# Two-layer graph attention kernel: order of the opening's transposes, splits and first row maxima

## What was changed

On ScalarE, relu and copy of the first transposes (`relu_h0(0)`) go ahead of the split of W0, and the high split of weight v goes behind both `scale_hw`; `relu_h0(1)` comes between these two. On VectorE the split of hT0 goes ahead of the low split of W0, and the low split of weight k ahead of `mask_alpha(0)`; in the first step alone, the first row maximum goes ahead of the second masking. On TensorE the transposes of pair 0 go ahead of M's third chunk instead of its fourth. No operation is added, removed or resized.

```diff
@@ ScalarE
+            relu_h0(0)
             split_hi_weight(W0)
-            relu_h0(0)
             for r in range(C):
                 m_row(r)
...
             exp_alpha(0)
+            scale_hw(0, 0)
             relu_h0(1)
-            scale_hw(0, 0)
+            scale_hw(0, 1)
             split_hi_weight(WV)
-            scale_hw(0, 1)
             split_hi_weight(WO)
@@ VectorE
             masks(0, 0)
+            split_h0(0)
             split_lo_weight(W0)
-            split_h0(0)
             for r in range(C):
                 m_row(r)
...
             split_lo_weight(WQ)
+            split_lo_weight(WK)
             mask_alpha(0)
-            split_lo_weight(WK)
             alpha_sums(0)
...
                 mask_scores(g, parity, 0)
-                mask_scores(g, parity, 1)
-                row_max(g, 0)
+                if prev:
+                    mask_scores(g, parity, 1)
+                    row_max(g, 0)
+                else:
+                    row_max(g, 0)
+                    mask_scores(g, parity, 1)
                 row_max(g, 1)
@@ TensorE
             for c in range(C):
-                if c == C - 1:
+                if c == C - 2:
                     pe.wait_ge(ident_ready, 1)
                     transpose_x0(0, True)
```

## The program it belongs to

```python
h = relu(layernorm(x))
q, k, o = h @ wq, h @ wk, h @ weight
alpha = softmax(relu(q @ k.T) * (adj != 0), axis=1)
x = x + alpha @ o
h = relu(layernorm(x))
q, k, v = heads(h @ Wq + bq), heads(h @ Wk + bk), heads(h @ Wv + bv)   # 16 heads of 32
s = where(adj == 0, -inf, q @ k.T * scale)
x = x + merge(softmax(s) @ v) @ Wo + bo
```

## The kernel as it stood

| | us |
|---|---|
| median of 3 runs (lowest to highest) | 1547.61 (1547.59 to 1548.6) |
| the profiled execution's own time | 1545.11 |
| its span | 1543.2 |
| PE busy | 1534.4 (99%) |
| DVE busy | 1079.5 (70%) |
| ACT busy | 901.5 (58%) |
| granted TensorE clock, mean | 1.0 |

### Its profile

One profiled execution on the slowest core, in us unless ns is written; L12 is line 12 of the kernel. 1 busy time (PEld: TensorE's weight loads), 2 busy tenths in 40 slices (PEclk: granted clock), 3 DMA queues, 4 the chain that ended last, 5 costly groups with the idle time before them and its releaser, 6 DMA issues.

```text
span 1543.2 us, 35448 instructions
## 1 busy us (share of the span) xinstructions
PE 1534.4 (99%) x13220; PEld 1347.3 (87%) x13220; DVE 1079.5 (70%) x2187; ACT 901.5 (58%) x3147; POOL 120.9 (8%) x103
## 2 busy tenths in 40 slices
PE   9999999999999999999999999999999999999998
PEld 5898888998888988889988889888898888898887
DVE  5777677676776776766767767677667677676765
ACT  4565565565555655655656656556555565565566
POOL 0000000000000000000000000000000000000000
PEclk9999999999999999999999999999999999999999
DMA  6100010000000000000000000001000010001000
GB/s 216 44 21 22 27 34 34 20 20 27 34 34 25 18 32 27 34 34 20 20 27 34 34 20 20 34 27 34 34 20 20 27 34 34 20 20 34 28 16 28
DMA packets 40389, 49.84 MB, mean 32 GB/s; under 512 B 3888, under 2 KB 20272, under 8 KB 40368
## 3 DMA queue, kind: packets, MB, share of 16 engines
q1 hardware_dynamic: 38640, 49.29, 9.2%
q10 hardware_dynamic: 1728, 0.27, 0.1%
HBM read 32.77 MB, written 16.78 MB: 32 GB/s over the span
## 4 chain that ended last, share of the span: by engine, by line
PE 97%; ACT 1%; DVE 1%; DMA 1%; SPq 0%; issue 0%; DVEq 0%
PE banks L731 12%; PE banks L732 12%; PE banks L733 12%; PE banks L720 11%; PE banks L721 11%; PE banks L719 11%; PE banks L881 8%; PE banks L853 5%; PE banks L892 4%; PE banks L784 4%; PE banks L799 4%; PE banks L743 4%; DMA xs<-in_L_gnn_weight 1%; ACT probs L387 0%; DVE w_lo L609 0%
## 5 line engine op out<-in xcount | busy, mean ns | idle before, releaser
L387 ACT ACTIVATE probs<-probs,nmax 128x128 f32<-128x128 f32 x1024 | 396.6, 394 | 3.2 <-DVE nmax L576 3.1
L570 DVE SCALAR_TENSOR_TENSOR probs<-banks,mask_add 128x512 f32<-128x512 f32 x256 | 170.3, 686 | 106.7 <-PE banks L881 55.9
L387 ACT ACTIVATION_READ_ACCUMULATOR probs<-probs,nmax 128x1 f32 x1024 | 197.1, 193 | 0.0
L396 ACT ACTIVATE probsT<-banks 128x512 f32<-128x512 f32 x256 | 145.0, 595 | 80.6 <-PE banks L881 78.8
L584 DVE TENSOR_TENSOR probs<-probs,rsums 128x512 f32<-128x512 f32 x256 | 179.4, 701 | 8.7
L576 DVE TENSOR_REDUCE nmax<-probs 128x4 f32<-128x512 f32 x256 | 171.0, 679 | 0.0
L378 ACT ACTIVATE qT<-banks,bq 128x256 f32<-128x256 f32 x128 | 60.7, 475 | 172.5 <-PE banks L733 172.5
L293 POOL TENSOR_TENSOR rstd<-var_eps,minus_half 128x2 f32<-128x2 f32 x64 | 44.6, 696 | 1374.6 <-DVE var_eps L494 1374.6
L881 PE MATMUL banks<-ident,probs 128*128 128x128 f32 x1024 | 151.8, 276 | 0.3 <-DVE probs L584 0.3
L731 PE MATMUL banks<-hT_hi,wq_hi 128*128 128x256 f32 x512 | 149.7, 292 | 0.0
L731 PE MATMUL banks<-hT_hi,m_hi 128*128 128x256 f32 x512 | 147.2, 288 | 1.0 <-DVE m_lo L614 1.0
(11 more groups left out here) (97 smaller groups left out, 3773.6 us busy)
## 6 DMA issues: line engine op xcount, KB each, us to landing
x_in_sb<-in_x SPq DMA_DIRECT2D x32, 512.0 KB, 3.2
out_x<-xs SPq DMA_DIRECT2D x31, 512.0 KB, 2.8
adj_sb<-in_adj SPq DMA_DIRECT2D x32, 128.0 KB, 2.1
adjT_sb<-in_adjT SPq DMA_DIRECT2D x32, 128.0 KB, 2.3
probs<-in_L_gnn_wq SPq DMA_DIRECT2D x4, 256.0 KB, 5.5
probsT<-in_L_gnn_wk SPq DMA_DIRECT2D x4, 256.0 KB, 5.7
xs<-in_L_gnn_weight SPq DMA_DIRECT2D x1, 1024.0 KB, 9.0
probs<-in_L_gnn_Wk SPq DMA_DIRECT2D x1, 1024.0 KB, 5.3
```

Source lines behind the costliest of these rows:

```text
L387: last = nc.scalar.activation(probs[:, s, j], probs[:, s, j], ACT.Exp, bias=nmax[:, s, j:j + 1], accum_out=sums[:, s, j:j + 1])
L396: nc.scalar.activation(probsT[:, u % SLOTS].rearrange("p h q -> p (h q)"), banks[:, tr_bank[u]], ACT.Copy).then_inc(probsT_ready, 1)
L570: nc.vector.scalar_tensor_tensor(probs[:, s], banks[:, 0:HC, i * P:(i + 1) * P], SCALE, mask_b, ALU.mult, ALU.add).then_inc(score_masked, 1)
```

## A guess before measuring

TensorE was taken to bound the kernel (99% of the span). Gains of 3.4 us less 0.4, 0.5 and 0.1 us gave 2.4 us, so 1545.2 us was expected, within 1544.1 to 1546.6.

## Timing with the edit

About level: a run takes 0.22% less time than it did.

The changed kernel took 1544.62 us (median of 13 executions, 1543.25 to 1546.54) against 1548.2 us before (13 executions beside them, 1547.44 to 1549.8). The ratio is 0.9978 with a 95% interval of 0.9969 to 0.9986: faster by 0.22%, about 3.4 us. That the gain is there is shown; the bound of 0.2% lies within the interval, so that it is not shown on which side of it the gain lies. The time is inside the forecast range; the gain is larger than the 2.4 us of the sum.

The account below looks back on a forecast made before the run.

Parts of the forecast that it names:

- the bound of 0.2%: Whole kernel: a gain within 0.2% counts as same; chances were faster 0.24, same 0.73, slower 0.03.
- the sum: TensorE's idle time in the opening: 3.4 - 0.4 - 0.5 - 0.1 = 2.4 us gained.
- The first part's term: First product with M: M's last low part done at 22.4 us instead of 23.8, gaining TensorE 1.3 us.
- The second part's term: Alpha chain: product of alpha and hw ends near 37.4 us instead of 40.8; 2.1 of 3.4 us in all.
- The row maximum's term: Step 0: moving the row maximum gains nothing and adds some 0.1 us of dependence.
- The rival: Weight k lands late; its split delays alpha's mask, hT0's split and xn1, step 0 eats the rest: 1548 us.

## Review

### Why the prediction was right in its range and too small in its sum

**The main cause of the measured outcome** is that TensorE no longer waits for weight W0 to land before it multiplies with M. Before, ScalarE and VectorE split W0 ahead of hT0 (a pair's first-layer input h, transposed) and of M's low parts, so that the first product with M, which needs nothing of W0, stood behind W0's load. In a second trace of the unchanged kernel W0 landed at 17.7 us and TensorE idled 3.56 us there. The unchanged kernel with nothing but W0's two splits moved behind M's took 1543.55 us against 1548.64, ratio 0.9972 (0.9961 to 0.9983), and idled 0.20 us.

**The first part's term was mis-sized.** The first part of the change puts pair 0's transposes ahead of M's third chunk, and the relu, copy and split of hT0 ahead of W0's splits. The prediction gave it 1.3 us: in the one trace of before, M's last low part would be written at 22.4 us instead of 23.8. With this part alone the ratio was 0.9981 (0.9972 to 0.999), 2.9 us of 1548.6. The prediction rightly saw that VectorE's order held up the product with M, but took VectorE's split of W0 as work of a fixed place and did not ask about the load that it waits for. The step that failed is taking that trace as typical. Its execution took 1545.11 us, under all three times known then (from 1547.59): 2.5 us that the trace could not explain, and no term of the sum asked where they were. They were there: in the second trace TensorE's idle time ahead of the first product with M is 2.6 us longer (3.56 against 0.96), and the products with M behind it, up to 28 us at a granted clock of 0.55 to 0.59, take 0.8 us longer; the span is 3.2 us longer. The Trainium skill (TensorE: Matmul & The Clock Gate, What's actually happening) says that the low clock is the default and that activity lifts it; the trace agrees, since 0.55 of 2.4 GHz stands next to its lower level of 1.2 GHz and the fall comes behind the idle stretch. With 1.3 us for this part, a gain within 0.2% got the largest chance; 0.22% was measured, with an interval that reaches to both sides of 0.2%.

**What the change brought in was not foreseen.** With the transposes one chunk earlier TensorE waits for x instead. The prediction had no term for this; in the one trace that it used x landed at 8.95 us, and in the six other traces with x in its old place in the load order at 10.0 to 11.3 us. In the trace after, TensorE waits 1.96 us at the transposes, and the clock is 0.50, that is 1.2 GHz, from 16 to 18 us. The last two chunks of M then take 8.56 us, against 7.03 us at a clock of 1.00 in the trace of the first part alone. This gives part of the gain back in some executions: 4 of the 13 after had a mean clock of 0.999 and took 1546.2 us (median), the 9 others, at 1.0, 1544.4. Only one of the four was traced, so that the wait for x in the others is inferred from their clock. With x loaded one place earlier there was no such wait, the clock was 1.0 in all 7 executions, and the time was 1543.43 us, ratio 0.9968 (0.9956 to 0.9979). This interval overlaps that of the change, so that the traces and the clocks show the cause, and the size in time stays uncertain.

**That the time fell in the range is in part luck.** The range, 1544.1 to 1546.6 us, was set on the first three times of before (median 1547.61) and so allowed for a gain of 1.0 to 3.5 us. The first part was worth more than its term, and the wait for x, which had no term, took some of that back. Without that wait, with x loaded earlier, the kernel took 1543.43 us, which is under the range.

**The second part's term held as a mechanism, and in size because two misses nearly cancel.** The second part puts weight k's low split ahead of alpha's mask and weight v's high split behind both scalings of hw (h times the weight W0). The prediction gave it 2.1 us at the product of alpha and hw and took back 0.4 us for a wait on hT0's split and 0.5 us for one on xn1, the normalised x of layer two, which leaves 1.2. With this part alone TensorE's waits for hw fell from 2.3 to 0.7 us; the 0.7 left is a later wait, ahead of 72.6 us. So 1.6 us were gained there and not 2.1; a wait of 0.3 us for hT0's split came up, and none for xn1. The first layer-two scores began at 57.9 us instead of 59.1, and 0.1 us of this difference was there already at the first product with M (24.38 against 24.52 us). The ratio, 0.9994 (0.9985 to 1.0003), does not separate the gain from none.

**The row maximum's term had the right sign.** The move of the first row maximum ahead of the second masking was put at 0.1 us of loss. VectorE lost 0.25 us in the first step, and from the start of the first layer-two scores to the end of the span the kernels with the move take 1487.6 us and those without it 1487.2 to 1487.3, each from one trace; the measured times do not show the difference:

| kernel | scores begin | span | difference |
|---|---|---|---|
| before, first trace | 56.04 | 1543.2 | 1487.2 |
| before, second trace | 59.10 | 1546.4 | 1487.3 |
| first part alone | 55.68 | 1542.9 | 1487.2 |
| second part alone | 57.89 | 1545.1 | 1487.2 |
| W0's splits moved alone | 54.24 | 1541.5 | 1487.3 |
| change without the row maximum's move | 56.56 | 1543.8 | 1487.2 |
| whole change | 56.24 | 1543.8 | 1487.6 |
| change with x earlier | 53.83 | 1541.4 | 1487.6 |

All else that differs lies ahead of the scores. In one sum: 2.9 us for the first part (its waits for x included) and 0.9 for the second, less 0.3, are 3.5 us; measured are 3.4. The first two figures each carry some 1.4 us to either side, so that the agreement is a loose one.

**The rival** that weight k lands late and holds up VectorE did not happen: in the trace after, k's low split ended at 34.8 us, the mask of alpha started 0.1 us behind TensorE's product for it, as in the trace before, and the split cost nothing.

What stays open is why x and W0 landed so much earlier in the first trace. In the traces with x in its old place the issue times of each lie within 0.3 us of each other.

### What to carry to other kernels

Where the profiled execution's own time lies outside the timed ones, find the stretch that may differ before you add up a trace; here it was the landing of the first loads. Where an engine runs in order, look for work that waits for a load ahead of work that does not need it: here moving W0's splits behind M's, and nothing else, gained as much as the larger reordering, within the intervals (0.9972 against 0.9978). Moving a consumer earlier only pays up to the landing of its own load; here a miss cost the gap (1.96 us) and the slow clock behind it (1.5 us on M's last two chunks).

### What the runs showed of the hardware

Loads issued in the same order at nearly the same times landed up to 2.4 us apart between traces: x at 8.95 to 11.34 us, W0 at 15.26 to 17.68 us.

The granted clock fell behind gaps of 1.96, 2.25, 3.37 and 3.56 us and not behind those of 0.70, 0.96 and 1.25 us. Behind the first two stand transposes (1.26 and 1.42 us), and in the first of them the clock is still at 1.00 up to 14.8 us, 0.7 us into the transposes, and at 0.50 from 15.2 us; behind 3.37 and 3.56 us stand products with M. No run shows whether a gap of 2 us lowers the clock without transposes behind it.

TensorE's start varied too. The weight loads of M's first chunk, on the whole change first and then on the first part alone, by their timelines:

```profile
5.02 0.30 PEld L942 LDWEIGHTS banks<-probsT,probs 128*128 128x128 f32 x2 [1.35 <-DMA probsT<-in_L_gnn_wk]
5.56 0.19 PEld L942 LDWEIGHTS banks<-probsT,probs 128*128 128x128 f32 x1 [0.24 <-issue]
```

```profile
6.08 0.34 PEld L938 LDWEIGHTS banks<-probsT,probs 128*128 128x128 f32 x1 [0.52 <-issue]
6.93 0.31 PEld L938 LDWEIGHTS banks<-probsT,probs 128*128 128x128 f32 x1 [0.52 <-issue]
7.48 0.19 PEld L938 LDWEIGHTS banks<-probsT,probs 128*128 128x128 f32 x1 [0.24 <-issue]
```

The loads shorten to 0.19 us at 5.6 us in one trace and at 7.5 us in the other, though the granted clock reads 1.00 there in both, and TensorE reached the transposes at 12.2 and at 13.2 us. The execution that sped up sooner then waited longer for x (1.96 against 0.70 us), lost the clock, and began the scores later (56.24 against 55.68 us), though it had the second part of the change as well. The Trainium skill (TensorE: Matmul & The Clock Gate, What's actually happening) says that the number of slow matmuls at the start varies between runs of one kernel, and these traces agree in that.
